# Expert results added into x by accumulating transfers, with changed orders and eight tail banks

## The edit

The 16 loads of pairs_y by SyncE and the 22 matmuls with the identity are gone. GpSimd instead issues eight transfers that read bfloat16 rows of pairs_y and add them to float32 x_sb: the first choice of batches 0 to 3, then the second choice of batches 0 to 3, each of the latter after the first transfer of its batch has landed. VectorE adds a shared-expert bank to x_sb only once both transfers of its batch have landed. The tail uses eight PSUM banks where it used six. Around the attention, some orders change: in the first batch the reciprocals are taken one tile at a time and the high parts of the probabilities are copied ahead of those of x; the epsilon of both layer norms is added by GpSimd, not VectorE; VectorE does x1(0, 0, 1) ahead of the statistics of batch 1; and scales, sends and splits move within their engine.

```diff
-        SY = [bank[4], bank[7], bank[5], bank[6], bank[2], bank[3]]
+        SY = [bank[at] for at in (4, 7, 5, 6, 2, 3, 0, 1)]
...
             sp.wait_ge(up_done, TILES)
-            for r in range(YRING):
-                sp.wait_ge(ye_out[r], 16 * ((TILES + YRING - 1 - r) // YRING))
             for g in range(G):
-                sp.dma_start(yg_sb[:, :, g, :], pairs_y_in[:, :, g, :]).then_inc(gathered[g], 16)
-
-            for g in range(G):
-                if g in BOTH:
-                    sp.wait_ge(sum_ready, g + 1)
-                else:
-                    sp.wait_ge(final_ready, sum(h not in BOTH for h in range(g + 1)))
+                sp.wait_ge(sum_ready, g + 1)
                 sp.dma_start(out_rows[:, g, :], x_sb[:, g, :]).then_inc(stored, 16)
...
-            def rstds(b, var, var_ready, rstd, ready):
+            def rstds(b, stat, stat_ready, var, var_made, rstd, ready):
 
                 g = slice(b * T, (b + 1) * T)
-                pool.wait_ge(var_ready, b + 1)
+                pool.wait_ge(stat_ready, b + 1)
+                nc.gpsimd.tensor_scalar(var[:, g], stat[:, g, 1], EPS, 1.0, ALU.add, ALU.mult).then_inc(var_made, 1)
+                pool.wait_ge(var_made, b + 1)
                 nc.gpsimd.tensor_tensor(rstd[:, g], var[:, g], mhalf[:, :], ALU.pow).then_inc(ready, 1)
...
             def normalise(b):
-                pool.wait_ge(rinv_ready, b + 1)
+                if b >= 1:
+                    pool.wait_ge(rinv_ready, T + b)
                 for t in range(T):
                     g = b * T + t
+                    if b == 0:
+                        pool.wait_ge(rinv_ready, t + 1)
...
+            for r in range(YRING):
+                pool.wait_ge(ye_out[r], 16 * ((TILES + YRING - 1 - r) // YRING))
+            for k in range(TOPK):
+                for q in range(B):
+                    here = slice(q * T, (q + 1) * T)
+                    if k >= 1:
+                        pool.wait_ge(gathered[q], 16 * k)
+                    pool.dma_start(x_sb[:, here, :], pairs_y_in[:, k, here, :],
+                                   accum_op=ALU.add).then_inc(gathered[q], 16)
...
             exps(0)
-            x_hi(0, 0, T)
             project_out(1, 0, 1)
             for j in range(B - 1):
                 p_out(j, 0, 2)
+                if j == 0:
+                    x_hi(0, 0, 2)
                 project_out(j + 1, 1 if j == 0 else 0, 2)
                 p_out(j, 2, T)
+                if j == 0:
+                    x_hi(0, 2, T)
...
-            maxes(0)
+            maxes(0, 0, 3)
+            sum_of(0)
+            maxes(0, 3, T)
+            for t in range(1, T):
+                sum_of(t)
             ln1_stats(0, 0, 2)
-            sums(0)
-            ln1_stats(0, 2, T)
-            ln1_end(0)
             for j in range(B - 1):
 
                 p_out(j, 0, 2)
+                if j == 0:
+                    ln1_stats(0, 2, T)
+                    ln1_end(0)
...
                 if j == 0:
+                    x1(0, 0, 1)
                     ln1_stats(1, 0, T)
                     ln1_end(1)
                     gate_parts()
-                x1(j, 0, 1)
                 if j >= 1:
                     x_out(j - 1, 0, 2)
+                    x1(j, 0, 1)
...
             for g in range(G):
+                if g % T == 0:
+                    dve.wait_ge(gathered[g // T], 16 * TOPK)
                 dve.wait_ge(sd_done, g + 1)
-                ins = nc.vector.tensor_tensor(x_sb[:, g, :], x_sb[:, g, :], SY[g % len(SY)][:, :], ALU.add)
-                ins.then_inc(sum_ready, 1)
-                dve.wait_ge(sum_ready, g + 1)
-                if g not in BOTH:
-                    dve.wait_ge(gathered[g], 16)
-                    nc.vector.tensor_tensor(x_sb[:, g, :], x_sb[:, g, :], yg_sb[:, 1, g, :], ALU.add).then_inc(final_ready, 1)
+                nc.vector.tensor_tensor(x_sb[:, g, :], x_sb[:, g, :], SY[g % len(SY)][:, :], ALU.add).then_inc(sum_ready, 1)
...
-            def add_rows(g):
-
-                pe.wait_ge(gathered[g], 16)
-                for k in range(TOPK if g in BOTH else 1):
-                    mm = nc.tensor.matmul(SY[g % len(SY)][:, :], ident_b[:, :], yg_sb[:, k, g, :],
-                                          start=False, stop=(k == 1 or g not in BOTH))
+                    mm = nc.tensor.matmul(SY[g % len(SY)][:, :], hi, sw2l_sb[:, m, :], start=False, stop=(m == HC - 1))
                 mm.then_inc(sd_done, 1)
...
-            for g in range(len(SY)):
+            for g in range(G):
                 shared_down(g)
-            for g in range(len(SY)):
-                add_rows(g)
-            for g in range(len(SY), G):
-                shared_down(g)
-                add_rows(g)
```

More of the change, by code:

```diff
@@ L102, in build @@
         mhalf = sb("mhalf", [P, T])
-        eps = sb("eps", [P, T])
         rstd1 = sb("rstd1", [P, G])
@@ L231, in build @@
         dve_step = sem("dve_step")
-        var1_ready, rstd1_ready, shift1_made, var2_ready, rstd2_ready = (
-            sem(n) for n in ("var1_ready", "rstd1_ready", "shift1_made", "var2_ready", "rstd2_ready"))
+        stat1_ready, var1_made, rstd1_ready, shift1_made = (
+            sem(n) for n in ("stat1_ready", "var1_made", "rstd1_ready", "shift1_made"))
+        stat2_ready, var2_made, rstd2_ready = (sem(n) for n in ("stat2_ready", "var2_made", "rstd2_ready"))
         zt_ready = sem("zt_ready")
@@ L252, in build @@
         ye_ready = [sem(f"ye_ready{i}") for i in range(2)]
-        gathered = [sem(f"gathered{g}") for g in range(G)]
+        gathered = [sem(f"gathered{q}") for q in range(B)]
         sum_ready = sem("sum_ready")
@@ L363, in _ @@
             nc.gpsimd.memset(mhalf[:, :], -0.5).then_inc(const_made, 1)
-            nc.gpsimd.memset(eps[:, :], EPS).then_inc(const_made, 1)
             nc.gpsimd.memset(chosen[:, :, :], 0.0).then_inc(const_made, 1)
@@ L374, in _ @@
             nc.gpsimd.memset(xs_sb[:, :, :, N:ROW], 0.0).then_inc(const_made, 1)
-            pool.wait_ge(const_made, 12)
+            pool.wait_ge(const_made, 11)
             nc.gpsimd.affine_select(out=ident_f[:, :], in_=ident_f[:, :], compare_op=ALU.not_equal, fill=1.0,
@@ L451, in _ @@
             x_lo(0, 0, T)
-            rstds(0, var1, var1_ready, rstd1, rstd1_ready)
+            rstds(0, stat1, stat1_ready, var1, var1_made, rstd1, rstd1_ready)
             shifts(0)
@@ L456, in _ @@
             normalise(1)
-            rstds(1, var1, var1_ready, rstd1, rstd1_ready)
+            rstds(1, stat1, stat1_ready, var1, var1_made, rstd1, rstd1_ready)
             shifts(1)
             x_lo(1, 0, T - 1)
-            rstds(0, var2, var2_ready, rstd2, rstd2_ready)
+            rstds(0, stat2, stat2_ready, var2, var2_made, rstd2, rstd2_ready)
             x_lo(1, T - 1, T)
@@ L464, in _ @@
             normalise(2)
-            rstds(2, var1, var1_ready, rstd1, rstd1_ready)
+            rstds(2, stat1, stat1_ready, var1, var1_made, rstd1, rstd1_ready)
             shifts(2)
@@ L468, in _ @@
             scale_rows(0)
-            rstds(1, var2, var2_ready, rstd2, rstd2_ready)
+            rstds(1, stat2, stat2_ready, var2, var2_made, rstd2, rstd2_ready)
             x_lo(2, T - 1, T)
@@ L472, in _ @@
             load_experts(3, 4)
+            normalise(3)
+            rstds(3, stat1, stat1_ready, var1, var1_made, rstd1, rstd1_ready)
+            shifts(3)
             send_rows(0, 0, 2)
[L475 to L481, removed]
+            x_lo(3, 0, 3)
+            send_rows(0, 2, 3)
+            x_lo(3, 3, T)
+            send_rows(0, 3, T)
+            rstds(2, stat2, stat2_ready, var2, var2_made, rstd2, rstd2_ready)
             scale_rows(1)
             send_rows(1)
-            rstds(3, var2, var2_ready, rstd2, rstd2_ready)
+            rstds(3, stat2, stat2_ready, var2, var2_made, rstd2, rstd2_ready)
             pool.wait_ge(swlo_ready, NC)
@@ L558, in scale_rows @@
                 if b == 0:
-                    act.wait_ge(const_made, 12)
+                    act.wait_ge(const_made, 11)
                 for t in range(lo, hi):
@@ L610, in _ @@
                 exps(j + 1)
-                shift_x(j, 0, 2)
+                shift_x(j, 0, 1)
+                if j >= 1:
+                    x_out(j - 1, 0, 2)
+                shift_x(j, 1, 2)
                 if j == B - 2:
@@ L614, in _ @@
                 if j >= 1:
-                    x_out(j - 1, 0, 2)
+                    x_out(j - 1, 2, T)
                 if j == B - 2:
                     scale_rows(0, 1, 2)
-                if j >= 1:
-                    x_out(j - 1, 2, T)
                 x_hi(j + 1, 0, 1)
@@ L625, in _ @@
                     gate_exp(j - 1)
[L626 to L629, removed]
+                x_hi(j + 1, 1, T - 1)
             p_out(B - 1, 0, T)
+            scale_rows(0, 2, T)
             x_hi(B - 1, T - 1, T)
@@ L658, in sw2_hi @@
                 nc.scalar.activation(sw2h_sb[:, :, :], sw2_sb[:, :, :], ACT.Copy).then_inc(sw2hi_ready, 1)
```

(41 more changed lines are left out.)

## The computation

```python
x = x + xattn(layernorm(x), ctx)        # x: (4, 512, 512) float32, ctx: (4, 512, 256)
x = x + ffn(layernorm(x))

def xattn(v, ctx):
    query, key = ctx @ Wq.T + bq, ctx @ Wk.T + bk
    attention = softmax(einsum('bnd,bmd->bnm', query, key))
    return einsum('bln,bmn->blm', v, attention)

def ffn(v):                              # 2048 tokens, 8 experts, 2 of them for each token
    scores = sigmoid(v @ gate.T)
    sel = top_k(scores + bias, 2)
    out = (silu(v @ sw1.T) * (v @ sw3.T)) @ sw2.T          # the shared expert
    for each of the two experts e of a token, with its score s:
        r = bfloat16(v * s)
        out += (silu(r @ w1[e].T) * (r @ w3[e].T)) @ w2[e].T   # in bfloat16
    return out
```

## Baseline

| | before |
|---|---|
| time, median of 3 runs | 259.95 us (259.54 to 260.83) |
| time of the profiled execution | 260.6 us |
| its span | 258.9 us |
| mean granted TensorE clock | 0.991 of full speed |
| busy: PE | 239.3 us (92%) |
| busy: DVE | 172.6 us (67%) |
| busy: ACT | 111.7 us (43%) |
| busy: POOL | 134.9 us (52%) |
| DMA, 230 to 240 us | 247 GB/s, busy share 0.81 |
| DMA, 240 to 250 us | 380 GB/s, busy share 1.08 |

### Profiler output for the unedited kernel

How to read it: one execution, slowest core, us unless ns; L and a number is a source line. 1 busy time by engine, 2 the same in 40 slices (tenths; PEclk the granted TensorE clock), 3 DMA queues, 4 the chain that set the end, 5 groups by cost and what they waited for, 6 DMA issues and landing times.

```text
span 258.9 us, 4051 instructions
## 1 busy us (share of the span) xinstructions
PE 239.3 (92%) x1143; PEld 152.0 (59%) x1143; DVE 172.6 (67%) x445; ACT 111.7 (43%) x215; POOL 134.9 (52%) x168
## 2 busy tenths in 40 slices
PE   8889999799998697899999998999999999997994
PEld 3336775557566567666678785644444445683772
DVE  0377977987899459978457932367777676225983
ACT  2487433762488563612767122244545444210000
POOL 3069931954164986686789720045677676710000
PEclk9999999999999799999999999999999999999999
DMA  4992990497029110137939955788999982019994
GB/s 122 331 320 78 300 302 14 172 269 130 0 109 218 46 65 22 43 110 128 180 116 161 263 182 91 89 197 167 195 173 162 204 163 74 26 51 302 362 404 181
DMA packets 52100, 42.19 MB, mean 163 GB/s; under 512 B 30318, under 2 KB 42095, under 8 KB 52080
## 3 DMA queue, kind: packets, MB, share of 16 engines
q1 hardware_dynamic: 35824, 26.70, 36.0%
q0 software_dynamic: 9808, 14.95, 25.9%
q10 hardware_dynamic: 6448, 0.29, 2.2%
HBM read 29.14 MB, written 14.88 MB: 170 GB/s over the span
## 4 chain that ended last, share of the span: by engine, by line
PE 27%; POOL 23%; DVE 18%; issue 13%; DMA 11%; ACT 3%; SPq 2%; ACTq 2%; POOLq 1%; DVEq 0%
POOL rows_x L437 10%; POOL pairs_y L504 10%; DMA xt_sb<-x_t_dram 3%; PE bank L1047 3%; PE bank L1023 3%; PE bank L1248 2%; PE bank L1113 2%; DVE negmax L741 2%; DMA w_sb<-pairs_y 2%; PE bank L1114 2%; PE bank L1115 2%; DVE ptl_sb L756 2%; DVE x_sb L841 2%; PE bank L1211 2%; PE bank L1209 2%
## 5 line engine op out<-in xcount | busy, mean ns | idle before, releaser
L504 POOL DMA_INDIRECT pairs_y<-ye_sb,dest_i x39 | 39.3, 1007 | 37.6 <-DVE dest_i L961 27.2
L1248 PE MATMUL bank<-w_sb,xs_sb 128*128 x156 | 40.1, 379 | 1.0 <-DMA xs_sb<-rows_x 1.0
L437 POOL DMA_INDIRECT rows_x<-xs_sb,slot_i x32 | 32.2, 1006 | 15.0 <-issue 8.4
L1113 PE MATMUL bank<-ptl_sb,xth_sb 128*128 128x512 f32 (+1 forms) x72 | 29.1, 404 | 1.6 <-DVE x_sb L841 1.6
L966 DVE TENSOR_TENSOR he_sb<-ge_sb,bank 128x256 bf16<-128x256 f32 x39 | 16.4, 420 | 19.2 <-ACT ge_sb L672 18.3
L672 ACT ACTIVATE ge_sb<-bank 128x256 f32<-128x256 f32 x39 | 14.9, 382 | 30.2 <-PE bank L1248 26.7
L1114 PE MATMUL bank<-pth_sb,xth_sb 128*128 128x512 f32 (+1 forms) x72 | 26.7, 371 | 0.0
L1115 PE MATMUL bank<-pth_sb,xtl_sb 128*128 128x512 f32 (+1 forms) x72 | 26.7, 370 | 0.0
L1264 PE MATMUL bank<-w_sb,het_sb 128*128 x78 | 23.4, 381 | 1.4 <-DVE het_sb L971 1.4
L447 POOL TENSOR_TENSOR xtl_sb<-xt_sb,xth_sb 128x512 fp32r<-128x512 f32 x16 | 20.3, 1285 | 4.4 <-ACT xth_sb L583 4.4
L1248 PEld LDWEIGHTS bank<-w_sb,xs_sb 128*128 128x128 bf16 x156 | 13.7, 98 | 10.9 <-issue 1.9
(11 more groups left out here) (198 smaller groups left out, 548.5 us busy)
## 6 DMA issues: line engine op xcount, KB each, us to landing
x_sb<-x_dram SPq DMA_DIRECT2D x4, 1024.0 KB, 9.6
xt_sb<-x_t_dram SPq DMA_DIRECT2D x4, 1024.0 KB, 5.4
w_sb<-w_t_dram POOLq DMA_DIRECT2D x8, 512.0 KB, 8.7
w_sb<-pairs_y SPq DMA_DIRECT2D x16, 256.0 KB, 5.9
out_dram<-x_sb SPq DMA_DIRECT2D x16, 256.0 KB, 6.4
w_sb<-w_t_dram POOLq DMA_DIRECT2D x8, 256.0 KB, 9.8
rows_x<-wqk_sb SPq DMA_DIRECT2D x8, 136.0 KB, 5.0
ctxb_sb<-ctx_t_dram SPq DMA_DIRECT2D x2, 512.0 KB, 8.0
```

Source lines behind the costliest of these rows:

```text
L437: pool.indirect_dma_start(out=rows_x, out_offset=bass.IndirectOffsetOnAxis(ap=slot_i[:, k, b * T + t:b * T + t + 1], axis=0), in_=rows_sb[ ...
L504: pool.indirect_dma_start(out=pairs_y, out_offset=bass.IndirectOffsetOnAxis(ap=dest_i[:, i:i + 1], axis=0), in_=ye_sb[:, i % YRING, :], in ...
L1113: nc.tensor.matmul(O[t % 2][:, m], xth_sb[:, c, cols], ptl_sb[:, c, m], start=(c == 0), stop=False)
L1248: mm = nc.tensor.matmul(HE[r][:, :], xet_sb[:, i % RING, c, :], w13_sb[:, bass.ds(experts[i], 1), c, :], start=(c == 0), stop=(c == NC - 1))
```

## Forecast, written ahead of the run

DMA engines bound the tail: from the last scatter at 230.5 us, about 2 us of start, 21.5 of accumulates and 10.8 of output reach 265, last stores 267; less 3 in front, span 264, time 265 us, range 256 to 275.

## Measured

Change in run time: +4.4%.

The changed kernel takes 271.44 us (median of 4 runs, 270.66 to 272.4) against 260.02 us before in the same comparison: ratio 1.0438, 95% interval 1.0394 to 1.0481. It is 4.4% slower. The profiled execution has a span of 269.4 us and a mean granted TensorE clock of 0.954.

The account below looks back on a forecast made before the run.

Parts of the forecast that it names:

- The direction: Whole kernel: slower by over 0.5%, chance 0.73, against 0.2 for faster and 0.07 for within 0.5%.
- TensorE's freed 5 us: Tail: 22 identity matmuls removed, issued at 0.23 us each, free 5 us of TensorE's time.
- the price of adding: Tail: accumulating transfers run at 390 GB/s if adding costs no more than copying, so they take 21.5 us.
- 36.5 us from the last scatter to the end: Tail: last scatter lands at 230.5 us, accumulates and output follow, tail ends near 267 us.
- forecast 16.5: Tail: after the last scatter at 230.5 us, no output starts until the fifth transfer lands near 247 us.
- the prediction's term: Tail: eight accumulating transfers write 8.4 MB of float32 at 390 GB/s, taking 21.5 us.
- if the read of the old x counts too: Tail: reading old x during accumulation could make the end up to 10 us later; no separate chance given.
- 3 us off for the orders: Front: copying probabilities first takes up to 1.66 us off, x1 ahead of statistics 2.37; some lost, 3 us counted.
- +8 in the tail: Tail: it ends near 267 us, against a span of 258.9 us before, as transfers grow.
- The way to a faster kernel: Tail: transfers charged by bfloat16 side, accumulates and output 21.5 us together, time 254 us; faster by over 0.5%, chance 0.2.
- TensorE through by about 248 us: Tail: TensorE alone, without the identity matmuls, would finish its shared matmuls by about 248 us.

## Review

### Why the prediction was right in direction and wrong in size

**Main cause.** The kernel became slower because the transfers that add into x take 4.05 us for each MB of float32 written, 1.5 times as long as transfers that cast and write the same bytes (2.71 us), and eight of them stand between the last scatter and the last store. With the new tail alone the kernel took 278.59 us against 260.36. With both parts of the change, but the transfers writing over x instead of adding, it took 259.41 us against 271.44. The rest of the new tail's cost is smaller: with the changed orders and the old tail the kernel took 254.01 us, so writing over x costs 5.4 us more than the old tail, and adding another 12.0. Copying bfloat16 rows, which writes half the bytes, took 255.23 us, so 4.2 of the 5.4 us go with the float32 bytes.

**The direction was right, and its mechanism held.** The prediction said that the accumulating transfers write 8.4 MB where the loads moved 4.2, that with the 4.2 MB of output the DMA engines would be busy long after TensorE could be through, and that TensorE's freed 5 us (22 identity matmuls) would be off the path. So it is: in the tail the DMA engines work without a gap from about 225 to 267 us while TensorE waits 18.7 us for a bank, and starting the first add 9.2 us earlier by another order of the transfers moved the time only to 270.32 us.

**The step that failed is the price of adding.** The prediction put all of the DMA work at 390 GB/s, "if adding costs no more than copying": 21.5 us for the eight transfers and 36.5 us from the last scatter to the end. As the price of a copy this was right. With the transfers writing over x they ran at 389 GB/s, the first add came 17.0 us after the last scatter (forecast 16.5), and the tail took 35.6 us. Adding ran at 260 to 268 GB/s: eight times 4.05 us are 32.4 us, 10.9 more than the prediction's term, the first add came 24.1 us after the last scatter, and the tail took 47.1 us. The prediction named this ("if the read of the old x counts too, it ends up to 10 us later") but kept it out of the sum. Counting the bytes read, 2 of source and 4 of old value where the copy's wider side has 4, would have given a factor of 1.5 and a tail of 36.5 + 10.7 = 47.2 us. That the count comes out does not show that the reading is the reason.

**The front was mis-sized the other way.** The prediction took 3 us off for the orders, from two pieces of batch 0 in the chain of waits (1.66 us of copies and 2.37 us of statistics). All orders together, with the old tail, brought 6.4 us (260.36 to 254.01), and the last scatter had landed 8.3 us earlier in the profiled execution of the changed kernel. The orders of the first batch alone gave 1.1 us of time (258.81 against 259.88); the last scatter landed 2.4 us earlier there, but the old tail gave 0.8 us of that back. The rest comes from the later moves and from GpSimd adding the epsilon, which the prediction did not price as gains. The traces point to GpSimd: it used to wait for the positions of batch 0 and send four scatters before it scaled the probabilities of batch 3 (at 85.28 us, now at 72.85), while TensorE was busy for only 1.76 us of 4 and its granted clock fell from 1.00 to a mean of 0.68 for 4 us. This attribution is read from the traces; the runs show only that most of the gain is not the first batch's.

**Added up:** forecast +8 in the tail and −3 in front, +5; measured +18.2 with the new tail alone and −6.4 with the orders alone, +11.4 together. The two errors had opposite signs and hid part of each other. That 271.44 us still lies inside a range of 256 to 275 is in part luck: with the 3 us of the forecast in front it would have been about 275, at the edge.

**The way to a faster kernel** in the prediction, that the transfers are charged by their bfloat16 side (254 us), did not come about: at that price one transfer would take 1.35 us, and even the copy took 2.71.

**What the prediction did not see:** that TensorE's work has to wait for the transfers. It counted TensorE through by about 248 us; in the changed kernel the last matmul ends at 260.4. The banks come free only when both transfers of a whole batch have landed; TensorE fills its eight banks, waits, and comes back at half clock with eight tiles left. With bfloat16 copies into an unread tile in place of the adding transfers, this set the end, and the kernel still took 255.23 us. With the adding it is hidden under the transfers. What the two added banks are worth is not shown, as no run changed them alone.

### What to carry to other kernels

Price a casting transfer by the bytes on its wider side, as the copy here came out at 389 GB/s of float32, and do not price one that adds as a copy; here it took 1.5 times as long. Work taken off a compute engine at the end of a kernel is worth nothing if the DMA engines, which are already needed there for the stores, have no room for what replaces it; here 22 matmuls were saved and the tail grew by 18.8 us. Where an engine works in a fixed order, look for work that another engine is waiting for and that stands behind an operation that itself has to wait; here TensorE waited 2.2 us for such work.

### What was not expected of the hardware

- An accumulating transfer from bfloat16 in DRAM to float32 in SBUF runs at about 266 GB/s of bytes written, the same transfer without adding at 389 GB/s, both alone on the DMA engines.
- GpSimd also needs longer to issue it: 1.28 us against 0.74 us for the same shape without adding.
- With stores beside it, the mix moves 300 to 313 GB/s (DMA view of the kernel after, about 251 to 260 us); once only stores are left, from 262.4 us on, 403 to 408 GB/s.
- After 8.0 us (bfloat16 copies), 11.1 us (float32 copies) and 18.7 us (adding) without matmuls in the tail, TensorE restarted at a granted clock of 0.50, which is 1.2 GHz: one matmul each 0.43 us in place of 0.23.
